# First layer rebuilt: table lookup by bf16 masks over four quadrants, indices cast by DMA, lookups interleaved with the rest of the layer

### What is the reference?

```python
def _L0_ffn_ref(x, lut, gate_idx, up_idx, down_idx):    # x (4, 1024, 256); idx (688, 256), (688, 256), (256, 688), values 0..15
    gate = einsum('bsh,oh->bso', x, lut[gate_idx])
    up = einsum('bsh,oh->bso', x, lut[up_idx])
    return einsum('bsh,oh->bso', silu(gate) * up, lut[down_idx])

def _L0_attn_ref(hidden_states, ...):
    h = layernorm(hidden_states) * ln_g + ln_b
    query, keys, values = lin(h, Wq, bq), lin(h, Wk, bk), lin(h, Wv, bv)
    qw = exp(lin(query, Wqa, bqa) * scale)
    qw = qw / cumsum(qw, axis=1)
    pooled_query = cumsum(qw * query, axis=1)
    mixed_keys = pooled_query * keys
    kw = exp(lin(mixed_keys, Wka, bka) * scale)
    kw = kw / cumsum(kw, axis=1)
    return cumsum(kw * mixed_keys, axis=1) * values

xn = layernorm(x)
x = x + _L0_attn_ref(xn, ...) + _L0_ffn_ref(xn, ...)
# the second layer (attention with 16 heads, FFN with routed experts) is left as it is
```

### What was edited?

Entries are looked up in groups of four. Each quadrant of 32 partitions holds the same index rows and is compared with its own entry, so one mask covers four blocks of index rows (128 x 4 x 512 elements) in bf16. The table holds each entry as three bf16 parts, 32 columns wide; a matmul writes 32 PSUM partitions (a column tile), and four of them, one for each block of rows, fill the 128. That is 36 masks and 432 matmuls. The indices are cast to bf16 by DMAs that GpSimd issues into a scratch tensor in DRAM, from where SyncE copies them to the four quadrants; the first two slices are cast straight into SBUF and repeated by matmuls with a shifted identity. PSUM then holds whole values, which ScalarE copies as high part and VectorE subtracts as low part. The features are cut in five chunks of 128 and one of 48, and gate and up of the last chunk share one matmul. The layer norm's gain is applied when the turned tokens leave PSUM, and not to the weights. All of the layer is put in a new order on every engine: lookups alternate with turns, projections, FFN chunks of the first block and scans. The splits of the second pass (`c_lo`) and the last weighting go to GpSimd. The second layer's code is the same.

```diff
-F0C = [116] * 5 + [F0 - 5 * 116]
+F0C = [P] * 5 + [F0 - 5 * P]
+WIDE_LAST = P // 2 + F0C[-1]
 LUT = 16
-FLAT0 = 4 * F0 + C0 * D
+FLAT0 = 4 * (F0 - F0C[-1]) + 2 * KD * WIDE_LAST + C0 * D
...
+LUT_ROWS = 32
+GROUPS = LUT // 4
+GU0 = 4 * sum(F0C[:-1]) + KD * WIDE_LAST
+SLICES = [(4 * P * c, 4 * P) for c in range(C0 - 1)] + [(GU0 - KD * WIDE_LAST, KD * WIDE_LAST)]
+SLICES += [(GU0 + 2 * D * n, 2 * D) for n in range(C0 // 2)]
+LOOK = [0, 1, 6, 2, 3, 7, 4, 5, 8]
+NL = len(LOOK)
+WIDEST = max(n for _, n in SLICES)
+REPEATED = 2
+PIECES = [(GU0, GU0 + 512), (1024, 2048), (GU0 + 512, FLAT0), (2048, GU0)]
...
+def last_pair0(t, k):
+    lo = GU0 - (KD - k) * WIDE_LAST
+    return t[:, lo:lo + HALF_P + F0C[C0 - 1]]
+def rows0(c):
+    return slice(0, P) if c < C0 - 1 else slice(HALF_P, HALF_P + F0C[c])
...
+    idx = region[:].bitcast(BF16).rearrange("p (b f) -> p b f", b=4)
+    idx_rows = nc.dram_tensor("idx_rows", [LUT_ROWS, 4, FLAT0], BF16)
...
+    table = sb("table", [P, GROUPS, PART, LUT_ROWS], BF16)
+    mask = sb("mask", [P, MASKS, 4, WIDEST], BF16)
...
+    first_rows = hid[:, 1, :].bitcast(BF16)
+    repeat = hid[:, 0, HALF_P:HALF_P + 4 * HALF_P].bitcast(BF16).rearrange("p (b m) -> p b m", b=4)
...
+    LOOK_BANKS = 2
...
+        def copy_indices(i):
+            lo, hi = PIECES[i]
+            sp.wait_ge(idx_cast[i], 16)
+            for q in range(4):
+                sp.dma_start(idx[q * LUT_ROWS:(q + 1) * LUT_ROWS, :, lo:hi], idx_rows[:, :, lo:hi]).then_inc(idx_in[i], 16)
...
+        def cast_first():
+            for h in range(2):
+                pool.dma_start(first_rows[h * HALF_P:(h + 1) * HALF_P, :], a["idx"][0:HALF_P, h, 0:REPEATED * 512]
+                               ).then_inc(rows_in, 16)
+        def cast_indices(i):
+            lo, hi = PIECES[i]
+            pool.dma_start(idx_rows.ap().rearrange("r (h s) f -> r h s f", h=2)[:, :, :, lo:hi],
+                           a["idx"][0:HALF_P, :, lo:hi].rearrange("(s r) h f -> r h s f", s=2)).then_inc(idx_cast[i], 16)
...
-            cols = LOOKUPS[i][1]
-            pe.wait_ge(mask_ok, n + 1)
-            for h in range(2):
-                if pair == 0:
-                    wait(pe, kept, 2 * (2 * i + h - LOOK_BANKS + 1))
-                ins = pe.matmul(ps[:, (2 * i + h) % LOOK_BANKS, 0:cols], table[:, pair, :], mask[:, n % MASKS, h, 0:cols],
-                                start=(pair == 0), stop=(pair == PAIRS - 1))
-            ins.then_inc(mask_used, 1)
+        def repeat_rows(i):
+            for b in range(4):
+                if i and b >= 2:
+                    pe.wait_ge(copied_act, b - 1)
+                pe.matmul(ps[:, repeat_bank(i, b), :], repeat[:, b, :], first_rows[:, i * 512:(i + 1) * 512], start=True,
+                          stop=True).then_inc(repeat_ps, 1)
+        def look_up(i, groups):
+            cols = SLICES[LOOK[i]][1]
+            if 0 in groups:
+                wait(pe, low_ok, i - LOOK_BANKS + 1)
+            for g in groups:
+                n = i * GROUPS + g
+                pe.wait_ge(mask_ok, n + 1)
+                for r in range(PART):
+                    for b in range(4):
+                        ins = pe.matmul(ps[b * LUT_ROWS:(b + 1) * LUT_ROWS, i % LOOK_BANKS, 0:cols], table[:, g, r, :],
+                                        mask[:, n % MASKS, b, 0:cols], start=(g == 0 and r == 0),
+                                        stop=(g == GROUPS - 1 and r == PART - 1))
+                ins.then_inc(mask_used, 1)
...
-        pe.wait_ge(table_hi, PAIRS)
-        pe.wait_ge(table_lo, PAIRS)
-        for i in range(NL):
-            for step in range(4):
-                look_up(i, 2 * step)
-                look_up(i, 2 * step + 1)
...
+        look_up(0, range(0, 4))
+        bias_of_norm(WQ)
+        look_up(1, range(0, 4))
+        turn(0, 0)
+        turn(0, 1)
+        look_up(2, range(0, 3))
+        turn(0, 2)
+        look_up(2, range(3, 4))
+        bias_of_norm(WK)
+        first_queries(0, 0)
+        bias_of_norm(WV)
+        first_queries(0, 1)
+        turn(0, 3)
+        turn(1, 0)
+        look_up(3, range(0, 1))
+        turn(1, 1)
         gate_and_up(0)
-        for c in range(KD):
-            second_queries(1, c)
-        for g in range(1, 2 * C0):
-            gate_and_up(g)
-            if g >= 2:
-                down_chunk(g - 2)
-            if g == 2 * C0 - 1:
-                pe.wait_ge(attn_ok, KD)
-                pe.wait_ge(hid_ok, 2 * C0 - 1)
-                add_attention(0)
-            for c in range(KD):
...
-        down_chunk(2 * C0 - 2)
-        down_chunk(2 * C0 - 1)
-        pe.wait_ge(attn_ok, NU)
+        look_up(3, range(1, 2))
+        second_queries(0, 0)
+        look_up(3, range(2, 3))
+        second_queries(0, 1)
+        gate_and_up(1)
+        first_queries(1, 0)
+        turn(1, 2)
+        look_up(3, range(3, 4))
+        turn(1, 3)
+        look_up(4, range(0, 1))
+        first_queries(1, 1)
+        look_up(4, range(1, 2))
+        gate_and_up(2)
+        look_up(4, range(2, 3))
...
+        look_up(8, range(3, 4))
+        late_values(0, 1)
+        gate_and_up(5)
+        down_chunk(4)
+        gate_and_up(6)
+        add_attention(0)
+        gate_and_up(7)
+        down_chunk(5)
+        gate_and_up(8)
+        down_chunk(6)
+        late_values(1, 0)
+        down_chunk(7)
+        gate_and_up(9)
+        down_chunk(8)
+        gate_and_up(10)
+        down_chunk(9)
+        gate_and_up(11)
+        late_values(1, 1)
+        down_chunk(10)
         add_attention(1)
+        down_chunk(11)
...
-        def keep(i):
-            lo, n = LOOKUPS[i]
-            act.wait_ge(mask_used, (i + 1) * PAIRS)
-            for h in range(2):
-                bank, rows = ps[:, (2 * i + h) % LOOK_BANKS, 0:n], slice(h * HALF_P, (h + 1) * HALF_P)
-                act.activation(f_hi[rows, lo:lo + n], bank[0:HALF_P, :], ACT.Copy).then_inc(kept, 1)
-                act.activation(f_lo[rows, lo:lo + n], bank[HALF_P:P, :], ACT.Copy).then_inc(kept, 1)
...
-                    act.activation(tok[:, kind, j, :], x_sb[:, b * TT + j, :], ACT.Identity, scale=scale[:, t],
-                                   bias=move[:, t]).then_inc(normed, 1)
+        def keep_high(i):
+            lo, n = SLICES[LOOK[i]]
+            act.wait_ge(mask_used, (i + 1) * GROUPS)
+            act.activation(f_hi[:, lo:lo + n], ps[:, i % LOOK_BANKS, 0:n], ACT.Copy).then_inc(high_ok, 1)
...
-        def masks(i, pairs):
-            lo, cols = LOOKUPS[i]
-            for pair in pairs:
-                n = i * PAIRS + pair
+        def masks(i, groups=range(GROUPS)):
+            lo, cols = SLICES[LOOK[i]]
+            if 0 in groups and i < REPEATED:
+                dve.wait_ge(copied_act, 4 * i + 2)
+                dve.wait_ge(copied_dve, 2)
+            elif 0 in groups:
+                dve.wait_ge(idx_in[piece_of(LOOK[i])], 4 * 16)
+            for g in groups:
+                n = i * GROUPS + g
                 wait(dve, mask_used, n - MASKS + 1)
-                dve.tensor_scalar(mask[:, n % MASKS, :, 0:cols], idx[:, :, lo:lo + cols], entry[:, pair:pair + 1], None,
+                dve.tensor_scalar(mask[:, n % MASKS, :, 0:cols], idx[:, :, lo:lo + cols], entry[:, g:g + 1], None,
                                   ALU.is_equal).then_inc(mask_ok, 1)
...
+        def keep_low(i):
+            lo, n = SLICES[LOOK[i]]
+            dve.wait_ge(high_ok, i + 1)
+            dve.tensor_tensor(f_lo[:, lo:lo + n], ps[:, i % LOOK_BANKS, 0:n], f_hi[:, lo:lo + n],
+                              ALU.subtract).then_inc(low_ok, 1)
...
+        masks(3, range(0, 1))
+        turned_low(0, 3)
+        masks(3, range(1, 2))
+        turned_low(1, 0)
+        turned_low(1, 1)
+        masks(3, range(2, 4))
+        masks(4, range(0, 2))
+        product(0)
+        sum_up(0, 0, 0)
+        sum_up(0, 0, 1)
         reciprocal(0, 0, 0)
-        product(0)
+        product(1)
         reciprocal(0, 0, 1)
-        for c in range(KD):
-            sum_up(0, 1, c)
+        keep_low(3)
+        turned_low(1, 2)
+        masks(4, range(2, 3))
+        turned_low(1, 3)
+        masks(4, range(3, 4))
+        product(2)
+        masks(5, range(0, 1))
...
```

More of the change, by code:

```diff
@@ L140, in routing_masks, with routing_rows @@
                            pattern=[[0, TT], [1, n], [-1, n]], channel_multiplier=0).then_inc(ready, 1)
[L141 to L164, removed]
+def routing_rows(pool, routing, ready, r):
+    rows = routing[0][r * LANE:(r + 1) * LANE, :]
+    wait(pool, ready, 6 + 2 * r)
+    pool.affine_select(out=rows, in_=rows, compare_op=ALU.is_ge, fill=0.0, base=0,
+                       pattern=[[1, CX * P]], channel_multiplier=-FX).then_inc(ready, 1)
+    wait(pool, ready, 7 + 2 * r)
+    pool.affine_select(out=rows, in_=rows, compare_op=ALU.is_ge, fill=0.0, base=FX - 1,
+                       pattern=[[-1, CX * P]], channel_multiplier=FX).then_inc(ready, 1)
+LUT_ROWS = 32
[8 more added lines that the diff above has]
```

(263 more changed lines are left out.)

494 lines of the change are left out of this document (225 added, 269 removed).

### What did one profiled run look like?

The page is one execution under the profiler, slowest core; times in us unless marked ns, Lnnn a source line. Parts: engine busy times, 40 slices in busy tenths (PEclk is TensorE's granted clock), DMA queues, the critical chain, the costliest instruction groups (busy, mean ns, idle before and its releaser), DMA issues.

```text
span 389.7 us, 4919 instructions; the slowest of 8 cores (382.6 to 389.7 us)
## 1 busy us (share of the span) xinstructions
PE 328.6 (84%) x1691; PEld 216.3 (56%) x1691; DVE 286.7 (74%) x429; ACT 199.2 (51%) x360; POOL 138.9 (36%) x134
## 2 busy tenths in 40 slices
PE   0499879987887989935999789999899999998975
PEld 0277547765676868933896667767633333322215
DVE  5999899869979598589748487777789888860004
ACT  4067966661343502321647333443467767777681
POOL 8300063077535372329547358655500001010000
PEclk9999989999999898976689699999999999999999
DMA  6990000087000000006045995000000000000001
GB/s 151 233 296 17 1 0 0 2 234 217 2 0 2 2 0 0 2 24 188 3 161 142 168 188 98 2 0 2 1 0 3 1 2 1 3 0 3 0 0 56
DMA packets 20978, 21.46 MB, mean 55 GB/s; under 512 B 3274, under 2 KB 18394, under 8 KB 20954
## 3 DMA queue, kind: packets, MB, share of 16 engines
q1 hardware_dynamic: 20954, 21.15, 21.8%
HBM read 18.21 MB, written 2.88 MB: 54 GB/s over the span
## 4 chain that ended last, share of the span: by engine, by line
PE 41%; DVE 11%; ACT 2%; issue 1%; DMA 1%; ACTq 0%
PE ps L1277 8%; PE ps L1259 7%; PE ps L1267 5%; DVE parts L1678 3%; PE ps L53 3%; PE ps L54 3%; PE ps L55 3%; PE ps L1189 2%; PE ps L1234 2%; PE ps L1238 2%; PE ps L1236 2%; ACT parts L1453 2%; DVE half_max L1564 1%; PE ps L1175 1%; PE ps L1179 1%
## 5 line engine op out<-in xcount | busy, mean ns | idle before, releaser
L1453 ACT ACTIVATE parts<-ps 128x512 f32<-128x512 f32 x128 | 65.8, 601 | 23.2 <-PE ps L1259 23.2
L356 PE MATMUL ps<-mask,table 128*128 128x464 f32 (+2 forms) x144 | 45.7, 447 | 20.3 <-DVE mask L632 19.9
L1654 DVE TENSOR_REDUCE half_max<-ps 128x1 f32<-128x512 f32 x90 | 56.0, 682 | 8.2 <-PE ps L1267 8.0
L632 DVE TENSOR_SCALAR mask<-region,entry 128x928 fp32r<-128x928 int32 (+2 forms) x72 | 53.3, 802 | 2.1 <-PE ps L356 2.0
L1259 PE MATMUL ps<-q_stack,k_stack 99*128 99x512 bf16 x128 | 45.3, 382 | 4.6 <-ACT parts L1453 3.2
L356 PEld LDWEIGHTS ps<-mask,table 128*128 128x128 f32 x144 | 27.0, 211 | 33.9 <-DVE mask L632 18.6
L1564 DVE TENSOR_REDUCE half_max<-ps 128x1 f32<-128x512 f32 x38 | 26.1, 687 | 12.0 <-PE ps L1189 12.0
L1277 PE MATMUL ps<-parts,v_sb 128*32 128x512 f32 x256 | 34.1, 605 | 0.1
L1267 PE MATMUL ps<-k_stack,q_stack 96*128 96x512 bf16 x90 | 33.7, 380 | 0.4 <-DVE half_max L1654 0.4
L1259 PEld LDWEIGHTS ps<-q_stack,k_stack 99*128 99x128 bf16 x128 | 11.7, 97 | 39.1 <-ACT parts L1453 24.7
L53 PE MATMUL ps<-xt_hi,gu_hi 128*128 128x512 f32 (+2 forms) x56 | 28.6, 511 | 0.0
(11 more groups left out here) (234 smaller groups left out, 839.1 us busy)
## 6 DMA issues: line engine op xcount, KB each, us to landing
k_stack<-k_parts SPq DMA_DIRECT2D x24, 128.0 KB, 4.6
region<-in_idx SPq DMA_DIRECT2D x5, 464.0 KB, 9.5
region<-in_idx SPq DMA_DIRECT2D x3, 512.0 KB, 10.4
k_parts<-parts SPq DMA_DIRECT2D x4, 384.0 KB, 2.7
q_stack<-q_parts SPq DMA_DIRECT2D x24, 64.0 KB, 4.5
region<-in_gate_w SPq DMA_DIRECT2D x2, 704.0 KB, 9.0
region<-in_up_w SPq DMA_DIRECT2D x2, 704.0 KB, 6.2
dn<-in_down_w SPq DMA_DIRECT2D x1, 1408.0 KB, 10.5
```

The source lines that it names most:

```text
L356: ins = pe.matmul(ps[:, (2 * i + h) % LOOK_BANKS, 0:cols], table[:, pair, :], mask[:, n % MASKS, h, 0:cols], start=(pair == 0), stop=(pair ...
L632: dve.tensor_scalar(mask[:, n % MASKS, :, 0:cols], idx[:, :, lo:lo + cols], entry[:, pair:pair + 1], None, ALU.is_equal).then_inc(mask_ok, 1)
L1453: act.activation(probs[:, s % 2, j, :], ps[:, (HG * t + j) % 3, :], ACT.Exp, scale=1.0 / HD ** 0.5).then_inc(exp_ok, 1)
L1654: dve.tensor_reduce(half_max[:, g % 2, u:u + 1], ps[:, max_bank(g, u), :], AX.X, ALU.max, negate=True).then_inc(reduced, 1)
```

### What were the times without the change?

| | before |
|---|---|
| median of 2 runs | 399.66 us (390.58 and 408.75) |
| profiled execution, its own time | 392.02 us |
| span of the profiled (slowest) core | 389.7 us |
| spans of the 8 cores | 382.6 to 389.7 us |
| mean granted TensorE clock, by core | 0.950 to 0.960 |
| busy: PE, DVE, ACT, POOL | 328.6, 286.7, 199.2, 138.9 us |
| first instruction of the second layer | at about 169.2 us |

### What was expected?

The prediction took VectorE to bound the first layer until lookups end near 77 us, then TensorE and the scan chain together. 392 - 20 (interleaving) - 4 (scans) - 2 (merging) + 4 (start) = 370 us, range 354 to 386.

### Did it help?

Run time went down by 2.8%.

The kernel after took 0.972 of the time before (95% interval 0.967 to 0.977), 2.8% less. The profiled executions took 392.02 us before and 378.34 us after. (The medians of all executions, 408.86 us of 10 before and 396.28 us of 11 after, hold many in which one die ran at a lower clock; they are not used here.)

A forecast was written before the change was run, and what follows sets the result against it.

The forecast's parts named there:

- VectorE bounds the kernel until the lookups end: First layer, until near 77 us: VectorE is the limit; 64 of 72 masks cost 48.8 us and lookup matmuls wait for them.
- interleaving gives back 20 us of TensorE's idle time: First layer, start left out: interleaving recovers 20 us of some 35 us TensorE idle time, 17 to 20 for masks.
- lighter scans another 4: First-layer scans: VectorE's lighter load there gives another 4 us.
- TensorE's work grows by 10 us or not at all: First-layer lookups: 432 matmuls cost 30 to 55 us against 32 us at best for the old 144.
- merging gives 2 us: Last feature chunk of the first layer: gate and up sharing a matmul gives 2 us.
- four column tiles overlap: Lookup matmuls on TensorE: 32-column matmuls overlap as in the second layer, where eight took 1.06 us, 0.13 us each.
- The rival, 433 us: Lookup matmuls: column tiles don't overlap, 432 take 95 us, 63 more than the old ones; chance of slower 0.08.
- a bf16 mask stays near 0.8 us: First-layer masks on VectorE: each of 2,048 16-bit elements takes near 0.8 us, so 36 take 30 us.
- The forecast saving of 24 us: First-layer masks: halving them to 36 takes about 24 us from VectorE.
- the start costs 4 us: Start of the first layer: the longer way of the first indices costs 2 to 4 us, 4 in the sum.

### Why the direction was right and the gain half of what was forecast

The forecast was 370 us (354 to 386), 22 us less than the 392 of the kernel before, by adding 20 us of idle time of TensorE won by interleaving, 4 us by lighter scans and 2 us by merged matmuls, less 4 us for a later start. The kernel after took 378.3 us in its profiled execution, 13.7 us less.

**The main cause of the 2.8%.** The first layer ends 12.9 us earlier (168.4 to 155.5 us, mean of the cores). In TensorE's account 9.0 us of this are less busy time (135.6 to 126.6 us) and only 3.9 us less idle time. The lookup matmuls alone are busy for 16.1 us less (45.5 to 29.4 us: 432 narrow ones of which four run at once, for 144 whole ones), while all else on TensorE takes 7.1 us more (90.1 to 97.2 us). The runs show that it takes the parts of the change together. Taking 20 us of masks from VectorE in the old order gave 3.0 us. All the new instructions with the lookups put ahead of the FFN gave 4.7 us. Interleaving them gave 8.2 us more, 6.5 us of it idle time of TensorE (25.7 to 19.2 us). But the interleaved order with 23.7 us of mask work put back was 6.8 us slower than the kernel before: it puts scans, reciprocals, low copies and masks in one queue on VectorE, and pays only with cheap masks. No run separates the four matmuls at once from the cheap masks.

**That VectorE bounds the kernel until the lookups end** was the step that failed first. It rested on VectorE at 19.1 of 20 us from 20 to 40 us and on the 16.8 us that 80 of the lookup matmuls of TensorE waited for masks. But 12.2 of the 16.8 us are the time from the beginning of the span to the first lookup matmul, which no interleaving touches; behind it TensorE waited 7.7 us for masks in all (4.8 us in the kernel after). And TensorE was at 19.5 of 20 us in the same stretch. With 27 masks left out, the lookups ended only 2.5 us earlier on the slowest core (74.8 and 77.3 us), and masks waited 7.7 us for TensorE. Two engines were nearly full there, and both rows said so.

**That interleaving gives back 20 us of TensorE's idle time, and lighter scans another 4**, was the term that made the sum too large. The 20 us were said to leave the start out, yet they were taken from 35 us of idle time and 17 to 20 us of waits for masks, both of which hold the 12.2 us of the start. From 12 us to the end of the layer TensorE was idle for 21.3 us, mean of the cores, less than the 24 us booked. This became 19.2 us: 2 us, not 24. The wait for masks became a wait for the low part of a lookup, which stands on VectorE behind a reciprocal of 3.33 us or two scans; one such wait took 4.40 us. Lower load doesn't cure it: without the wide reciprocals (VectorE 13.5 us less busy) the layer ended 3.9 us earlier, with a third fewer lookup matmuls 0.9 us, with both 4.7 us.

**That TensorE's work grows by 10 us or not at all, and merging gives 2 us,** missed the larger part of the gain. The 30 to 55 us for the new lookup matmuls were set against 32 us "at best" for the old ones (which is up to 23 us more, not 10), and the sum had no term for either. The old ones were really busy for 45.5 us. Part of that was probably drain, the time from a matmul's start to its end when none follows: they came in pairs, each counted to its end while the next mask was not there. With 27 masks left out the same 144 matmuls were busy for 40.9 us, which fits. The time stayed inside the stated range partly by luck: 22 us of the idle time did not come, and 9.0 us of busy time went where 2 us had been forecast. No run shows what the merged matmuls gave by themselves.

**The clock** was not in the sum. The mean granted clock from 12 us on fell from 0.965 to 0.948: 5.2% of 143.5 us is 7.5 us lost to it, against 3.5% of 156.4 us, 5.5 us, before, so about 2 us of the gain went there, by an estimate that counts idle time like busy time. After a wait of 4.40 us the matmuls ran for some 5 us at half the rate (granted clock 0.50, which is 1.2 GHz and not 2.4). In the kernel with the masks written twice the mean was 0.917, with the lookups ahead 0.915. The Trainium skill, "TensorE: Matmul & The Clock Gate", Part 1, says that the default state is throttled and that activity releases it; the trace agrees in this stretch, where the half rate follows a wait and ends while the matmuls run on.

**That four column tiles overlap** was right. 36 matmuls took 2.13 us, 0.059 us each, where whole ones start 0.22 us apart; 432 were busy for 30.6 us and 30 to 55 us had been forecast. The rival, 433 us because they run one after another, did not happen. The Trainium skill, "TensorEngine Tiling (Array Packing)", Key Properties, says that tiles can execute in parallel and that changing the tiling mode drains the array. The first matmul of 128 columns behind a lookup, at 71.44 us, takes 0.50 us and its successor starts 0.34 us later, where 0.235 us is usual. That would fit a drain of some 0.1 us, but it doesn't show one: the matmul at 75.60 us has the same 0.50 and 0.34 us, and it follows other whole matmuls after a pause of 0.14 us, with no change of mode.

**That a bf16 mask stays near 0.8 us** was nearly right: the median of 36 is 0.745 us for 2,048 elements, but the mean is 0.94 us, so they cost 33.2 us and not 30, as masks that run wholly beside GpSimd work took 1.16 us or more. The forecast saving of 24 us was 20 us.

**That the start costs 4 us** was nearly right as a row and wrong as a term: the first lookup matmul starts at 15.4 us (12.2 us before), 3.2 us later. But a kernel whose first index rows are constants, so that TensorE starts 6 us earlier, ends the layer only 0.4 us earlier (1.9 us at most, if the 1.5 us are added by which the kernel before was longer beside it), since most of the lead is lost by the third lookup, whose indices aren't there yet.

**What stays open.** The runs show that neither VectorE's load, TensorE's load nor the start alone bounds the new first layer, nor the first two together. The remaining suspect is the fixed order of instructions, above all where VectorE makes the low parts, with the half-rate clock behind the long waits; no run moves the low parts or isolates the clock. Of the 7.1 us that TensorE's other work grew by, the eight new matmuls that repeat the first indices are 3.4 us on the slowest core; for the rest the lower clock and the change between narrow and whole matmuls are candidates, and no run shows either.

### What carries over to other kernels?

When a row shows one engine full, read the others of the same stretch before the gain is booked: taking 20 us from VectorE gave 3 us, with TensorE at 19.5 of 20 us beside it. Take the start out of a sum of waits first: 12.2 of 19.9 us of waits for masks were the time before the first lookup matmul. Cheaper work and interleaving have to be judged together, for the interleaved order was 8 us better than lookups ahead of the rest when masks were cheap, and 7 us slower than the old kernel when they were dear. Don't count idle time as recoverable until it is said which instruction will stand in front of the one waited for; here 21.3 us of idle time became 19.2 us.

### What did the runs show of the hardware?

A bf16 mask of 2,048 elements took 0.70 to 0.75 us in all 61 rows, over the eight cores, that have one mask and no GpSimd work beside it, also while DMA was busy throughout (20 to 30 us). Six masks of 1,024 fp32r elements took 4.07 us together in the kernel before, at 72.4 us with GpSimd idle, 0.68 us each, so an element of the new masks cost about half. Beside GpSimd a mask stretches: the 38 rows that lie wholly beside its work took 1.16 to 3.77 us. One took 3.69 us, while GpSimd ran from 41.34 us on without a gap (its rows to 44.1 us are shown):

```profile
41.41 3.69 DVE L838 TENSOR_SCALAR mask<-region,entry 128x2048 bf16<-128x2048 bf16 x1
```

```profile
41.34 1.31 POOL L364 TENSOR_TENSOR c_lo<-stage,c_hi 128x512 fp32r<-128x512 f32 x1
42.57 1.29 POOL L134 MEMSET expert_of<- 96x1408 bf16 x1
43.78 0.33 POOL L135 MEMSET before<- 128x256 bf16 x1
```

The Trainium skill, "GPSIMD Engine Reference", Specifications, states that GpSimd's SBUF interfaces are shared with VectorE, with contention against instructions in a two-port mode or with two SBUF inputs. The stretching agrees with it, if the masks run in such a mode, which no row shows; and no run here takes GpSimd's work away.
